# Two half chains of factors at the barrier, and one product for the degrees of both slabs

**Trace summary.** One profiled execution on the slowest core, in us unless ns is written; L12 is line 12 of the kernel. 1 busy time (PEld: TensorE's weight loads), 2 busy tenths in 40 slices (PEclk: granted clock), 3 DMA queues, 4 the chain that ended last, 5 costly groups with the idle time before them and its releaser, 6 DMA issues.

```text
span 971.6 us, 8116 instructions
## 1 busy us (share of the span) xinstructions
PE 947.0 (97%) x2638; PEld 456.1 (47%) x2638; DVE 725.9 (75%) x1133; ACT 220.1 (23%) x807; POOL 177.9 (18%) x105
## 2 busy tenths in 40 slices
PE   4999999999999999999999999999999999999997
PEld 1344444444444545545454444444444444444455
DVE  3579788887777776677767777777777977777764
ACT  0447655465111111111101000000016111101111
POOL 2767887775000000000000000000012000000000
PEclk9999999999999999999999999999999999999999
DMA  9999999999999989898798999999977899999900
GB/s 265 332 310 350 354 346 308 296 283 299 332 311 312 278 262 298 249 284 257 264 294 261 306 304 295 313 302 324 287 253 172 276 319 315 326 298 284 308 17 22
DMA packets 157946, 273.71 MB, mean 282 GB/s; under 512 B 6192, under 2 KB 38992, under 8 KB 157904
## 3 DMA queue, kind: packets, MB, share of 16 engines
q1 hardware_dynamic: 80992, 137.34, 47.1%
q10 hardware_dynamic: 76512, 135.31, 44.9%
q0 software_dynamic: 400, 0.54, 0.2%
HBM read 271.07 MB, written 2.10 MB: 281 GB/s over the span
## 4 chain that ended last, share of the span: by engine, by line
PE 90%; DMA 4%; ACTq 3%; ACT 1%; issue 1%; POOL 1%; DVE 1%
PE agg L1033 82%; DMA raw<-in_adj 4%; PE agg L980 2%; PE y L1098 2%; ACTq L267 2%; ACTq L292 1%; ACT projected L437 1%; PE agg L989 1%; PE y_own L1114 1%; PE y L1096 1%; PE y_own L1067 1%; POOL projected L384 0%; PE rows_turned L1106 0%; PE own_turned L1056 0%; PE sums L1079 0%
## 5 line engine op out<-in xcount | busy, mean ns | idle before, releaser
L729 DVE STREAM_TRANSPOSE turned<-raw 128x1024 f32<-128x1024 f32 x496 | 605.0, 1234 | 201.3 <-PE agg L1033 160.9
L1033 PE MATMUL agg<-turned,odd 128*128 128x512 f32 x960 | 419.6, 593 | 1.7 <-ACT odd L547 1.7
L1033 PEld LDWEIGHTS agg<-turned,odd 128*128 128x128 f32 x960 | 179.5, 191 | 210.7 <-issue 205.2
L1033 PE MATMUL agg<-turned,even 128*128 128x512 f32 x512 | 227.0, 601 | 6.9 <-DMA even<-in_x 4.9
L1033 PE MATMUL agg<-turned,projected 128*128 128x512 f32 x512 | 220.6, 593 | 0.0
L384 POOL TENSOR_TENSOR projected<-raw 128x1024 f32<-128x1024 f32 x64 | 149.1, 2363 | 65.4 <-DMA raw<-in_adj 47.9
L1033 PEld LDWEIGHTS agg<-turned,even 128*128 128x128 f32 x512 | 97.0, 193 | 124.9 <-issue 107.9
L1033 PEld LDWEIGHTS agg<-turned,projected 128*128 128x128 f32 x512 | 97.3, 191 | 120.3 <-issue 119.8
L437 ACT ACTIVATE projected<-projected 128x256 f32<-128x256 f32 x256 | 102.6, 403 | 45.1 <-POOL projected L384 38.2
L425 POOL TENSOR_TENSOR even<-even,normed_t 128x512 f32<-128x512 f32 x7 | 8.8, 1265 | 496.2 <-ACT normed_t L534 496.2
L478 ACT ACTIVATE std<-mean_var,eps 128x4 f32<-128x4 f32 x30 | 9.0, 299 | 192.8 <-DVE mean_var L793 192.7
(11 more groups left out here) (142 smaller groups left out, 330.5 us busy)
## 6 DMA issues: line engine op xcount, KB each, us to landing
raw<-in_adj SPq DMA_DIRECT2D x112, 1024.0 KB, 14.4
raw<-in_adj ACTq DMA_DIRECT2D x112, 1024.0 KB, 16.0
raw<-in_adj SPq DMA_DIRECT2D x32, 256.0 KB, 9.8
raw<-in_adj ACTq DMA_DIRECT2D x32, 256.0 KB, 10.8
raw<-in_adj SPq DMA_DIRECT2D x16, 512.0 KB, 14.5
raw<-in_adj ACTq DMA_DIRECT2D x16, 512.0 KB, 16.0
out<-even SPq DMA_DIRECT2D x28, 64.0 KB, 14.2
even<-in_x SPq DMA_DIRECT2D x8, 128.0 KB, 10.5
```

The source lines that it names most:

```text
L729: done = nc.vector.transpose(turned[:, p % TURNED_RING].rearrange("p b (g r) -> p g b r", g=GROUPS), squares)
L1033: last = nc.tensor.matmul(agg[:, k % 2, :], operand, turned[:, p % TURNED_RING, b, :], start=n == 0 and b == 0, stop=n == PAIRS - 1 and b ...
```

**Timings so far.**

| what | value |
|---|---|
| time, median of 3 runs | 974.73 us (974.39 to 975.7) |
| the profiled execution's own time | 973.4 us |
| span of its profile | 971.6 us |
| TensorE busy | 947.0 us, 97% of the span |
| VectorE busy | 725.9 us, 75% |
| ScalarE busy | 220.1 us, 23% |
| the chain that ended last, TensorE's share | 90% |
| of it, products of line 1033 | 82% |

**Reference program.**

```python
# layer 0
out = (1 / (sum(adj, axis=1) + beta))[:, None] * (adj @ x + beta[:, None] * x) @ kernel + bias
# layer 1
out = maximum(concat([x, adj @ x]) @ W.T + b, 0)
# layer 2
h = adj @ (x @ W) + b
h = gamma * (h - mean(h, axis=0)) * rsqrt(var(h, axis=0) + 1e-5) + beta
out = where(h >= 0, h, 0.2 * h)
# layer 3
out = x @ W_self + (adj @ x / clip(sum(adj, axis=1), 1)) @ W_neigh
# after each layer: x = layernorm(x + out) over the features
```

**Change tried.** The two accumulating products for the degrees become one product whose 32 columns hold the parts of both slabs; ScalarE copies twice the columns, and VectorE adds the two slabs with one reduction ahead of the inversion. At the barrier, the first set's statistics, variances, root, factors and normalization are done for blocks 0 and 1 and then for blocks 2 and 3. Between the steps of the first chain of factors stand the variances of blocks 2 and 3, between those of the second the statistics of the next 512 rows (set 1), which before stood in the one chain. The statistics of set 2 no longer stand in the chain of set 1; they come by themselves after it.

```diff
+        slab_degrees = rows_turned[:, 1, 5 * BLOCK_SET:(5 + SLABS) * BLOCK_SET].rearrange("p (t b) -> p t b", t=SLABS)
...
             def copy_degrees(c):
...
+                of_slabs = sums[:, 0:SLABS * GROUPS].rearrange("p (t g) -> p t g", t=SLABS)
                 for q in range(QUADRANTS):
-                    done = nc.scalar.activation(row_degrees[lanes(q)],
-                                                sums[lanes(q), BLOCK_SET * q:BLOCK_SET * (q + 1)], ACT.Copy)
+                    done = nc.scalar.activation(slab_degrees[lanes(q)],
+                                                of_slabs[lanes(q), :, BLOCK_SET * q:BLOCK_SET * (q + 1)], ACT.Copy)
...
-            def root_first():
-                act.wait_ge(first_var, 1)
-                nc.scalar.activation(std[:, 0, :], mean_var[:, 0, :, 1], ACT.Sqrt, bias=eps[:, 0:1]).then_inc(first_std, 1)
+            def root_first(h):
+                act.wait_ge(first_var, h + 1)
+                nc.scalar.activation(std[:, 0, two(h)], mean_var[:, 0, two(h), 1], ACT.Sqrt, bias=eps[:, 0:1],
+                                     ).then_inc(first_std, 1)
...
-            def normalize_first():
-                act.wait_ge(first_norm, 1)
-                for b in range(BLOCK_SET):
+            def normalize_first(h):
+                act.wait_ge(first_norm, h + 1)
+                for b in (2 * h, 2 * h + 1):
...
-                    if b < 2:
+                    if h == 0:
                         done.then_inc(first_normed, 1)
-                done.then_inc(x_normed, 1)
+                if h:
+                    done.then_inc(x_normed, 1)
...
             scale_products(2)
-            root_first()
+            root_first(0)
             scale_products(3)
-            normalize_first()
+            root_first(1)
+            normalize_first(0)
+            normalize_first(1)
...
             def invert(c):
                 dve.wait_ge(degree_copied, c + 1)
+                step(nc.vector.tensor_reduce(row_degrees, slab_degrees.rearrange("p t b -> p b t"), AXIS.X, ALU.add))
...
                 count(nc.vector.reciprocal(first, std[:, parity, blocks]))
-                dve.wait_ge(rows_flipped, following)
-                row_statistics(following, 0)
+                if following:
+                    dve.wait_ge(rows_flipped, following)
+                    row_statistics(following, 0)
                 settled()
...
-                row_statistics(following, 1)
+                if following:
+                    row_statistics(following, 1)
+                else:
+                    nc.vector.bn_aggr(mean_var[:, 0, 2, :], stats[:, 0, 2, :])
                 settled()
...
-                row_statistics(following, 2)
+                if following:
+                    row_statistics(following, 2)
+                else:
+                    nc.vector.bn_aggr(mean_var[:, 0, 3, :], stats[:, 0, 3, :]).then_inc(first_var, 1)
                 settled()
...
-                step(row_statistics(following, 3))
+                if following:
+                    step(row_statistics(following, 3))
...
             def variances_first():
                 for h in range(2):
                     dve.wait_ge(first_flipped, h + 1)
                     for b in (2 * h, 2 * h + 1):
                         last = row_statistics(0, b)
-                step(last)
-                for b in range(BLOCK_SET):
-                    last = nc.vector.bn_aggr(mean_var[:, 0, b, :], stats[:, 0, b, :])
-                last.then_inc(first_var, 1)
+                    step(last)
+                    if h == 0:
+                        for b in range(2):
+                            last = nc.vector.bn_aggr(mean_var[:, 0, b, :], stats[:, 0, b, :])
+                        last.then_inc(first_var, 1)
...
-            def factors_first():
-                dve.wait_ge(first_std, 1)
-                row_factors(0, self_rstd[:, 0:BLOCK_SET], slice(0, BLOCK_SET), first_norm, following=1)
+            def factors_first(h):
+                dve.wait_ge(first_std, h + 1)
+                row_factors(0, self_rstd[:, two(h)], two(h), first_norm, following=h)
...
-            factors_first()
+            factors_first(0)
+            factors_first(1)
             for m in range(1, CHUNKS):
+                if m == 2:
+                    dve.wait_ge(rows_flipped, m)
+                    statistics(BATCHNORM, m)
                 variances(BATCHNORM, m)
                 if m > 1:
                     turn(SAGE, 0, TURNED_RING + m - 3)
-                factors(BATCHNORM, m, m + 1 if m + 1 < CHUNKS else None)
+                factors(BATCHNORM, m, m + 1 if 1 < m < CHUNKS - 1 else None)
...
             def degrees(c):
...
-                for t in range(SLABS):
-                    last = nc.tensor.matmul(sums[:, 0:GROUPS], fold[:, :, :].rearrange("p u j -> p (u j)"),
-                                            row_parts[:, c % 2, t, :], start=t == 0, stop=t == SLABS - 1)
-                last.then_inc(degree_done, 1)
+                nc.tensor.matmul(sums[:, 0:SLABS * GROUPS], fold[:, :, :].rearrange("p u j -> p (u j)"),
+                                 row_parts[:, c % 2, :, :].rearrange("p t g -> p (t g)"), start=True, stop=True,
+                                 ).then_inc(degree_done, 1)
```

More of the change, by code:

```diff
@@ L823, in row_factors @@
                 held = blocks.stop - blocks.start
-                of = sums[:, 0:2 * BLOCK_SET] if layer == BATCHNORM else rows_turned[:, 1, 3 * BLOCK_SET:5 * BLOCK_SET]
+                of = sums[:, blocks.start * BLOCK_SET:] if layer == BATCHNORM else rows_turned[:, 1, 3 * BLOCK_SET:5 * BLOCK_SET]
                 first, minus_first = (of[:, BLOCK_SET * i:BLOCK_SET * i + held] for i in range(2))
```

**Effect.** Run time stayed within half a per cent, down by 0.37%.

The kernel after takes 971.75 us (median of 6 runs, 970.47 to 972.43); the kernel before, beside it, 975.22 us (6 runs, 974.32 to 977.9). The ratio is 0.9963, 95% interval 0.9953 to 0.9973: 2.6 to 4.6 us less. The profiled execution after took 971.85 us with a span of 970.0 us. TensorE is busy 944.9 us of it (947.0 before), VectorE 728.1 us (725.9), ScalarE 220.3 us (220.1); of the chain that ended last 90% is TensorE's, as before.

The account below looks back on a forecast made before the run. The prediction took TensorE's chain of products to set the end where the change acts; 1.2 us from the degrees plus 0.85 us at the barrier gave about 2.1 us less, 972.6 us, range 971.6 to 973.9.

Parts of the forecast that it names:

- What bounds the kernel there: In the degree layer from about 82 us, and behind the barrier, TensorE's products set the end; VectorE's extra addition stays off the path.
- The degrees, 1.2 us forecast: Degree layer: two passes instead of four at an unchanged 0.0875 us each, in seven pieces on the chain, 7 x 0.175 = 1.2 us.
- The barrier, 0.85 us forecast: Before the last layer's first product: two blocks' factors need no next rows, so the product starts near 728.75, not 729.61.
- The other blocks and the later rows: Behind the barrier: the other two blocks normalized near 730.2, before TensorE asks for them; later rows keep their place ahead.
- The way to slower: Second chain and unhidden statistics make TensorE wait at a later pair in two row sets, 1.5 us each: 975.6 us; slower 0.03.

**Why the prediction was right, and which term was too small.**

The main cause of the measured outcome is the sum of two independent pieces on TensorE's chain: fewer passes for the degrees, and a chain at the barrier that no longer waits for the flips of the next rows. Each was measured alone beside the kernel before: with the one product for the degrees alone the kernel took 972.78 us against 974.57 us (ratio 0.9981, interval 0.9973 to 0.9990), with the new barrier alone 973.31 us (0.9987, interval 0.9978 to 0.9995). The whole change took 971.75 us against 975.22 us (0.9963, interval 0.9953 to 0.9973); 972.6 us, 2.1 us less than 974.73, was forecast, within 971.6 to 973.9. The time lies in that range, 0.15 us from its lower end; the gain was larger than the sum, 2.5 us by the traces and 3.5 us by the medians. That the time came out nearer to the forecast than the gain did is partly luck: the kernel before took 0.5 us more beside the kernel after than the 974.73 us that the forecast started from.

**What bounds the kernel there: right.** In the degree layer and behind the barrier the chain that ended last is TensorE's products without a gap, so what is taken from TensorE there comes off the end. From the first unbroken product to the last column statistics of the third layer the time fell from 638.27 to 636.71 us. The added reduction on VectorE (0.15 us in the trace after) does not show in it.

**The degrees, 1.2 us forecast: the mechanism right, the term too small.** The products that fold the row sums into degrees are a short piece of the chain in each row set. I divided the 0.35 us of the old piece by its four passes and took 0.0875 us for each. The piece after is 0.14 us for two passes, not 0.175, so seven pieces gave 7 x 0.21 = 1.5 us. The starts of the weight loads (PEld, LDWEIGHTS, which bring a product's fixed operand into TensorE) show why the average misled. Their timeline before:

```profile
87.83 0.19 PEld L1079 LDWEIGHTS sums<-row_parts,fold 128*128 128x128 f32 x1 [0.24 <-issue]
88.25 0.41 PEld L1079 LDWEIGHTS sums<-row_parts,fold 128*128 128x128 f32 x3 [0.24 <-issue]
88.59 0.30 PEld L1033 LDWEIGHTS agg<-turned,even 128*128 128x128 f32 x2
```

and after:

```profile
88.37 0.19 PEld L1054 LDWEIGHTS agg<-turned,even 128*128 128x128 f32 x1 [0.24 <-issue]
88.80 0.19 PEld L1099 LDWEIGHTS sums<-row_parts,fold 128*128 128x128 f32 x1 [0.24 <-issue]
89.23 0.19 PEld L1099 LDWEIGHTS sums<-row_parts,fold 128*128 128x128 f32 x1 [0.24 <-issue]
89.34 0.30 PEld L1054 LDWEIGHTS agg<-turned,even 128*128 128x128 f32 x2
```

The first load of the piece starts 0.43 us after the load before it, at the rhythm of the 512-column passes, and is hidden behind one of them. Only the loads that follow a short pass come closer, 0.11 us apart (89.23 to 89.34; before, three in 88.59 - 88.25 = 0.34 us). So the piece costs little for its first pass and about 0.11 us for each further one: three further before, one after, and the two that are gone are the 0.35 - 0.14 = 0.21 us saved. The Trainium skill, page "TensorE: Matmul & The Clock Gate", section "LDWEIGHTS (loading the stationary operand)", gives a load's time as its columns over 1.2 in ns, by which an estimate for 128 columns is 107 ns. The spacing of 0.11 us agrees with it; the records of the single loads are longer, 0.19 us, and overlap. That it is the loads, and not the accumulation into the same columns, was read from the traces and not tried by itself.

**The barrier, 0.85 us forecast: right, in size and in steps.** From the last column statistics of the third layer to the first product of the last layer it took 8.08 us before and 7.23 after. I had said that the factors of two blocks would be complete before the next rows' flips and that ScalarE, with a rectifier and a second root to do first, would then set the start. In the trace after, the factors are complete at 727.13 us, ScalarE's rectifier runs from 726.69 and its root from 727.41, and the normalization starts at 727.60. The size fits more closely than its working: the forecast named the rectifier that had started at 727.29 in the old profile, with 0.81 us, and 0.30 us for the root, which end to end would put the normalization at 728.40; it wrote 728.15 and did not show the step. In the trace the normalization starts 0.91 us after the rectifier, not 1.11, because neighbouring instructions of ScalarE overlap by about 0.1 us. Nor did the forecast say why the rectifier should start no earlier than before: ScalarE stood idle 0.55 us ahead of it, until GpSimd's addition for the next rows had freed its buffer. Whether the normalization would come earlier if it stood ahead of that rectifier was not tried.

What the forecast did not part is which half of this edit carries the gain, and the runs did. With one chain for all four blocks but no statistics of the next rows in it, the stretch is 7.41 us; with two half chains that still carry these statistics, it is 8.07 us. So 0.67 of the 0.85 us comes from no longer waiting for the next rows in the middle of the chain (for TensorE to have turned them back), and the halves add 0.18 us on top of that and 0.01 us without it.

**The other blocks and the later rows: right.** Blocks 2 and 3 were normalized 1.47 us after the first product started (728.84 + 0.81 - 728.18), before its pair was done (1.95 us). The later rows kept their place: from the first product to the last instruction it was 239.06 us, 239.18 before. The way to slower that I named, a second chain and statistics no longer hidden that make TensorE wait at later pairs, did not occur.

**What the sum left out.** The traces give 1.56 + 0.85 + 0.12 = 2.5 us (the degree layer to the barrier, the barrier, and behind it); the medians fell by 3.5 us, and by 3.1 us in a second group of runs. The sum had no term for the clock of TensorE, which can hold part of the remaining 0.6 to 0.9 us. In the profile of the kernel with the degrees alone changed, TensorE was granted its lower level (0.50) from about 729.7 to 733.1 us, behind an idle stretch of 1.70 us, and lost 1.7 us. Of 39 executions of the kernel before, 16 had a mean granted clock under 0.999, and by the medians these were 1.7 us longer than the others in one group and 1.1 us in the other; of 12 of the kernel after, one had, and it was not longer. Among executions with a clock of 0.999 or more the medians of before and after are 2.7 us apart. But with products that nothing reads put into that idle stretch, the kernel before took 974.30 us against 974.44 us (ratio 0.9998, interval 0.9990 to 1.0007): its executions over 975.0 us were gone, but the median was not lower by more than the noise. So how much of the rest the clock explains stays open.

**What to carry to other kernels.**

Work put between the steps of a chain to hide its latency is free only if its own data are there in time: here the statistics of the next rows cost the chain 0.67 us, for they waited for a flip that the chain itself did not need. Before splitting a chain in halves, see what its steps wait for; and after shortening it, look for the engine that is next in line (here a rectifier for later rows that stands ahead of the normalization on ScalarE and itself waits 0.55 us for GpSimd). For short products between long ones, count the passes behind the first, not the average of the piece. And read a lower mean clock together with the time: it costs something only where TensorE has work.

**What the runs showed of the hardware.**

- In one profile the granted clock of TensorE fell from 1.00 to 0.50 during the first products behind 1.70 us of idle time and stood there from about 729.7 to 733.1 us, which cost 1.7 us; in the profile of the kernel before the same idle time was followed by 1.00. The Trainium skill, page "TensorE: Matmul & The Clock Gate", section "Part 1: The HAM clock gate (the "warmup" mystery)", names two states, 2.4 GHz and half of it, set by how busy the array has been. The rows show these two levels, and not what chose between them from one execution to the next.
- In all eight profiles the granted clock also fell at the very end, behind TensorE's last product: in the kernel after that product ended at 965.18 us, and from 969.0 us to the end at 970.0 us the clock was 0.50. This lowers the mean clock of an execution and costs no time.
- A short f32 pass between 512-column passes added about 0.03 us where it stood first, and about 0.11 us where it followed another short pass (0.35 us for four, 0.14 us for two), with 16 columns as with 32.
